# Cross attention: which pieces of the next weights the first projections wait for

## The diff under test

The wait for the new weights ahead of the first projection of half 1 stays as it was in the self attention. In the cross attention it becomes two: ahead of the first query projection for pieces 0 and 1 of the new weights (`WQ // 512` is 2 there), and ahead of the first key projection (`i == groups`, the third job) for all three.

```diff
                 for kind, i, job, k in slot_jobs(h, j, first, last, late):
                     if kind == "proj":
-                        if b == 1 and i == 0:
+                        if b == 1 and causal and i == 0:
+                            pe.wait_ge(wp_done, (kv + 1) * NWP + WP0)
+                        elif b == 1 and not causal and i == 0:
+                            pe.wait_ge(wp_done, kv * NWP + WP0 + WQ // 512)
+                        elif b == 1 and not causal and i == groups:
                             pe.wait_ge(wp_done, (kv + 1) * NWP + WP0)
                         project(h + 1, 1 - b, i, job, psJ[BANK[b][k]], jobs_back(h, k, last))
```

## The program it belongs to

```python
q = (text_hidden @ Wq).reshape(B, T_text, 16, 128).transpose(0, 2, 1, 3)
k = (vision_tokens @ Wk).reshape(B, T_vis, 8, 128).transpose(0, 2, 1, 3)
v = (vision_tokens @ Wv).reshape(B, T_vis, 8, 128).transpose(0, 2, 1, 3)
k = jnp.repeat(k, 2, axis=1)
v = jnp.repeat(v, 2, axis=1)
scores = jnp.einsum('bhtd,bhsd->bhts', q, k) / scale
...
attn = jax.nn.softmax(scores, axis=-1)
out = jnp.einsum('bhts,bhsd->bhtd', attn, v)
...
return out @ Wo
```

## Where the time went without the edit

| | |
|---|---|
| median of 3 runs | 1399.34 us (1397.55 to 1402.41) |
| profiled execution: time, span | 1399.79 us, 1398.2 us |
| TensorE (PE) busy | 1308.2 us, 94% of the span |
| VectorE (DVE) busy | 1025.2 us, 73% |
| ScalarE (ACT) busy | 809.7 us, 58% |
| GpSimd (POOL) busy | 372.2 us, 27% |

### Profiler output for the unedited kernel

One profiled execution on the slowest core, in us unless ns is written; L12 is line 12 of the kernel. 1 busy time (PEld: TensorE's weight loads), 2 busy tenths in 40 slices (PEclk: granted clock), 3 DMA queues, 4 the chain that ended last, 5 costly groups with the idle time before them and its releaser, 6 DMA issues. The chain is left out here.

```text
span 1398.2 us, 24596 instructions
## 1 busy us (share of the span) xinstructions
PE 1308.2 (94%) x7941; PEld 714.1 (51%) x7941; DVE 1025.2 (73%) x1966; ACT 809.7 (58%) x1464; POOL 372.2 (27%) x605
## 2 busy tenths in 40 slices
PE   7988999999999999998897999999878999999993
PEld 4444444444444444443344555555445556666771
DVE  5847777777777777777788888898778655566676
ACT  5537566666666666666547666665754444345552
POOL 5402010111101020201367565564346000000025
PEclk9999999999999999999999999999988999999997
DMA  8618576767575757668434453535575865677653
GB/s 257 176 66 158 112 153 112 151 111 152 106 156 105 154 108 158 120 147 158 100 118 76 75 140 71 133 73 101 105 190 199 265 188 176 220 238 241 226 153 120
DMA packets 447644, 205.13 MB, mean 147 GB/s; under 512 B 396864, under 2 KB 411200, under 8 KB 447552
## 3 DMA queue, kind: packets, MB, share of 16 engines
q1 hardware_dynamic: 444416, 195.62, 59.1%
q0 software_dynamic: 2560, 8.39, 1.8%
q10 hardware_dynamic: 576, 0.00, 0.0%
HBM read 87.38 MB, written 16.45 MB: 74 GB/s over the span
## 5 line engine op out<-in xcount | busy, mean ns | idle before, releaser
L1619 DVE SCALAR_TENSOR_TENSOR X<-xa_SC,xa_rs,X 128x1024 f16<-128x1024 f32 x128 | 164.3, 1283 | 98.6 <-issue 97.9
L1419 ACT ACTIVATE X<-xa_SC,xa_rs 128x1024 f16<-128x1024 f32 x128 | 147.1, 1149 | 110.3 <-POOL xa_rs L1066 110.3
L1273 PE MATMUL xa_psS<-xa_KT,xa_QT 128*128 128x512 f16 x768 | 186.4, 379 | 6.0 <-DVE xa_mn L1661 4.6
L1285 PE MATMUL att_psO<-wide,xa_V 128*128 128x512 f16 x768 | 172.6, 382 | 8.1 <-DMA wide<-X 8.1
L1066 POOL TENSOR_SCALAR xa_rs<-xa_rc,flag 128x1 f32<-128x1 f32 x128 | 34.2, 267 | 517.7 <-DVE xa_rc L1612 517.7
L1661 DVE CUSTOM_DVE_ANT_0 xa_SC<-xa_psS,maskb 128x1024 f32<-128x1024 f32 x128 | 154.9, 1210 | 5.3 <-PE xa_psS L1273 3.2
L1441 ACT ACTIVATE xa_SC<-xa_SC,xa_mn 128x1024 f32<-128x1024 f32 x128 | 145.4, 1136 | 14.4 <-DVE xa_mn L1661 14.3
L1285 PEld LDWEIGHTS att_psO<-wide,xa_V 128*128 128x128 f16 x768 | 74.3, 98 | 102.7 <-issue 16.9
L1273 PEld LDWEIGHTS xa_psS<-xa_KT,xa_QT 128*128 128x128 f16 x768 | 73.4, 98 | 90.6 <-DVE xa_mn L1661 9.4
L1441 ACT ACTIVATE sa_SC<-sa_SC,sa_mn 128x128 f32<-128x128 f32 (+3 forms) x128 | 71.5, 559 | 67.3 <-DVE sa_mn L1661 67.1
L2166 PE MATMUL rmoe_psG<-rmoe_XGT,W 128*128 128x352 f16 (+6 forms) x768 | 108.4, 291 | 2.1 <-DVE rmoe_XGT L2274 2.1
(11 more groups left out here) (326 smaller groups left out, 2332.6 us busy)
## 6 DMA issues: line engine op xcount, KB each, us to landing
first<-in_L_ffn_w_dram SPq DMA_DIRECT2D x12, 2048.0 KB, 11.8
W2raw<-in_L_ffn_w_dram SPq DMA_DIRECT2D x8, 2048.0 KB, 9.2
expert_rows_dram<-zeros SPq DMA_DIRECT2D x10, 512.0 KB, 5.1
xa_WPraw<-in_L_xattn_Wq_dram SPq DMA_DIRECT2D x8, 512.0 KB, 4.7
xa_WOraw<-in_L_xattn_Wo_dram SPq DMA_DIRECT2D x8, 512.0 KB, 4.4
first<-in_L_ffn_wq_dram SPq DMA_DIRECT2D x4, 1024.0 KB, 7.6
first<-in_L_ffn_wo_dram SPq DMA_DIRECT2D x4, 1024.0 KB, 5.7
first<-in_L_ffn_w_dram SPq DMA_DIRECT2D x8, 512.0 KB, 5.0
```

Source lines behind the costliest of these rows:

```text
L1273: last = nc.tensor.matmul(psS[j % NSC][:, c:c + cw], QT[b][:, hq, g, t * P:(t + 1) * P], KT[b][:, hk, c:c + cw], start=(q == 0), stop=(q = ...
L1285: last = nc.tensor.matmul(psO[:, c:], V[b][:, hv, blk, :], PT[g % NPT][:, blk, hp, c:], start=(blk + q == 0), stop=(blk == NBLK - 1 and q ...
L1419: nc.scalar.activation(PN[j % NPN][:, 0:w // P, 0, :], by_block(SC[j % NSC], w), ACT.Identity, scale=rs[:, j % 4:j % 4 + 1]).then_inc(norm ...
L1619: nc.vector.scalar_tensor_tensor(out=PN[j % NPN][:, 0:w // P, 1, :], in0=by_block(SC[j % NSC], w), scalar=rs[:, j % 4:j % 4 + 1], in1=PN[j ...
```

## Measured

The edit saved 0.7% of the run time.

Over five runs each, run side by side, the kernel after takes 1388.0 us in the median (1387.03 to 1391.78) and the kernel before 1400.15 us (1397.55 to 1402.41). The ratio is 0.993, with a 95% interval of 0.9917 to 0.9943, so 8 to 12 us less. The two medians lie 12.15 us apart, a little more than that interval holds; the spans of the profiled executions are 9.9 us apart. The predicted direction came out, and so did the size within 2 us or so: 8.1 us were forecast, and the ratio makes it 9.8 us. By the ratio, 1399.34 us would have become 1389.5 us.

What follows compares the result with a forecast made beforehand. The prediction took TensorE to bound the kernel, busy for 77.57 of 80 us in the cross attention. Its sum was 1399.3 - 8.6 (stalls removed) + 0.5 (a gap elsewhere) = 1391.2 us, range 1388.5 to 1395.5.

Steps and rivals of the forecast that it cites:

- the stall is on the path that sets the end: Cross attention, first query projection of a half: seven waits for GpSimd's last weight split, 8.6 us together, all removed by the change.
- the wait ahead of the key projection, two steps later, costs nothing: Key projection, behind two query projections and two score tiles: its wait for the third piece is free even 1.2 us earlier.
- the rest of the half moves forward with TensorE: Scores, casts and splits after the projection should move forward with it; VectorE and ScalarE have a quarter of their time free.
- The gain of 8.6 us: Cross attention: seven TensorE waits for the last weight split sum to 8.6 us, and the change removes them.
- Half a microsecond taken off for a gap that opens elsewhere: About 0.5 us of the gain lost to a late score bank or a transpose with 1.2 us less slack.
- The phases behind keep their length: Phases after the cross attention start when it ends and should keep their length.
- The way to no gain: TensorE gets ahead, then waits as much for VectorE to free score banks; time stays 1399 us; chance within 0.3%: 0.11.

## Looking back

### Why the prediction was right, and what it missed

The main cause of the measured outcome: in seven halves of the cross attention TensorE, which otherwise runs there without a gap, stood still ahead of the first query projection for a split of key and value weights which that projection does not read. The change took these stalls away. From the first projection of the cross attention to the first one in the main loop of the self attention, the profiled execution went from 632.26 to 622.42 us, 9.84 us less, against 9.9 us in the span and 8 to 12 us in the timed runs (ratio 0.993, 0.9917 to 0.9943).

- That the stall is on the path that sets the end: right. With the wait left as it was and only the split of the key and value weights (the third piece) moved one step earlier, the kernel took 1389.95 us beside 1399.07, the same gain within the noise. With the third split made 1.12 us longer in the kernel before, the seven waits grew by 7.8 us and the time by 10 us (7 to 12); nothing was taken up later.
- That the wait ahead of the key projection, two steps later, costs nothing: right. In the changed kernel the third split ended 6.5 us before the first key projection. Made 1.12 us longer there, it still ended 5.4 us before it, and that kernel took 1389.98 us beside 1399.07 for the kernel before.
- That the rest of the half moves forward with TensorE: right. From one second query projection to the next, the six such halves in the loop took 37.88 us before and 36.44 to 36.54 after.
- The gain of 8.6 us, the seven stalls as the list of TensorE's waits sums them: too small by about 1.1 us. The prediction let the projection start at the end of the scores' row ahead of it. An idle time in that list is counted from the end of the matmul before it, and that end lies 0.16 us behind the point at which the next matmul can start: scores of 1.46 us are followed 1.30 us after their start when nothing is in the way. So each stall cost its idle time plus 0.16 us, 2.60 - 1.30 = 1.30 us for the first with its 1.14 us of idle time. Over seven, 8.6 + 7 x 0.16 = 9.7 us, where 9.84 were measured. The Trainium skill, "TensorE: Matmul & The Clock Gate", under "Step-by-step: what each phase is for", says that the drain of one matmul overlaps the fill of the next; the overlapping rows here agree, with 1.46 us of duration at 1.30 us of spacing. The Trainium skill, "Perfetto Trace Analysis", under "Summary: the profiler window per engine type", says that the end of a TensorE row is estimated; no run here shows how far it is from the true one.
- Half a microsecond taken off for a gap that opens elsewhere: this step failed. TensorE's list of waits has no new one up to the last matmul of the cross attention, and it was busy for 80.00 of the 80 us from 200 to 280, where it had been for 77.57. The two errors point the same way and add up to the 1.7 us between the sum of the prediction, 8.1 us, and the 9.84 us measured.
- The phases behind keep their length: right as far as the runs show, though not in the one profiled execution of the changed kernel. There an expert's weights landed late and TensorE waited 2.16 us, and the rest took 686.66 us instead of 684.50. The kernel with the third piece split early and the changed kernel with the longer third split both took 684.7 us.
- The way to no gain, a wait for the score banks in place of the old one: it did not come. TensorE's waits for the score banks read 3.1 us in two waits in the main part of the phase, before and after.

### What to carry to other kernels

Where an engine that is otherwise full waits for a count of pieces, ask which of them the next instruction reads: a wait split by reader, or the late piece moved ahead, gives back the whole stall, provided the reader of the late piece comes later than the piece does (here 6.5 us later). To price such a stall on TensorE, compare the spacing of starts with and without it (2.60 and 1.30 us here) rather than the idle time in the trace (1.14 us), which misses the overlap of two matmul rows. And check that a step elsewhere belongs to the change by its recurrence: the 2.2 us lost in the experts came in one of the three profiled kernels with the same gain.

### What the runs showed of the hardware

In one place a stall was followed by a slower clock and cost more than its length. With the third split doubled in the kernel before, one of seven waits of 2.3 to 2.4 us was followed by a stretch, 506 to 512 us, at a mean granted clock of 0.72, between the two levels of 1.2 and 2.4 GHz, the upper of which reads 1.00. The 12 matmuls behind it took 4.09 us instead of 2.76, and the half 1.69 us more; the other six waits of that length had nothing of the kind behind them. In the other four kernels, one with such stalls of 1.1 to 1.3 us and three without them, every slice of 5 us from 85 to 670 us read 1.00. That the stall caused the fall is likely from this but not shown: it came once, in one profiled execution.
